# Routed pairs 0 to 3 taken from the counts of 24 attention tiles and placed behind the last output projection, with a third masked score bank in tiles 0 to 11

### What is the reference?

```python
def block(x):                                   # x: (2, 2048, 256)
    h = layernorm(x)
    q, k = rope(h @ Wq.T), rope(h @ Wk.T)       # 16 heads of 16
    v = h @ Wv.T
    q, k = elu(q) + 1, elu(k) + 1
    # causal linear attention, position t:
    #   num = q_t @ sum_{s<=t} k_s v_s^T ,  den = max(q_t . sum_{s<=t} k_s, 1e-6)
    x = x + (num / den) @ Wo.T
    xn = rms_norm(layernorm(x), norm_scale)
    scores = xn @ w_router.T                    # 8 experts
    top, idx = top_k(scores, 2)
    w = softmax(top)
    for j in range(2):                          # of expert e = idx[j]
        u, gate = split(xn @ w_up[e].T)         # 512 and 512
        y_j = (u * silu(gate)) @ w_down[e].T
    return x + w[0] * y_0 + w[1] * y_1 + layernorm(x)
```

### Which lines change?

Pairs 0 to 3 are planned from counts that exist once 24 tiles are ranked: only full tiles of an expert's region that are already scattered can be taken, and 24 tiles always hold eight of them in pairs. `early_counts`, `early_cums`, `early_places` and `early_tables` compute the first 8 table entries beside attention tiles 27 and 28; the full tables, for the remaining entries, are computed beside pairs 1 and 2. Pair 0 is loaded and transposed while the last attention tile runs, and its first products stand behind `output_projection(tiles - 1)`. The last tile's statistics, ranks and scatter, the pad rows and the last eight weight pieces (twelve before) stand among pairs 0 to 3; attention tiles 30 and 31 take two pieces each. The 26 products with no use are gone. In tiles 0 to 11, score bank 1 is masked by VectorE, where ScalarE copied it behind a mask product of TensorE.

```diff
-WARM, WARM_MORE = 20, 6
+EARLY_PAIRS = 4
...
-        for k in range(tiles - 2 - FIRST_SPLIT):
+        for k in range(tiles - FIRST_SPLIT):
             splits_at.append(splits_at[-1] + 2)
         def masked_banks(n):
 
-            return [2, 3] if n < FIRST_SPLIT else [3]
+            return [1, 2, 3] if n < FIRST_SPLIT else [3]
...
+        early = 2 * EARLY_PAIRS
+        counted = 3 * XRING
+        assert early == experts and counted - 1 in group_end_at
+        assert counted * P >= (experts - 1) * (2 * P - 1) + EARLY_PAIRS * 2 * P
+        counted_group = group_of[counted - 1] + 1
+        counted_at = group_starts[counted_group] + group_sizes[counted_group] + 1
+        up_first, down_first = up_pieces - 2 * KC, down_pieces - 2
+        split_order = list(range(up_first)) + list(range(up_pieces, up_pieces + down_first))
+        split_order += list(range(up_first, up_pieces)) + list(range(up_pieces + down_first, up_pieces + down_pieces))
+        late_pieces = split_order[splits_at[-1]:]
+        assert len(late_pieces) == 8 and late_pieces[1] == up_pieces + down_first - 1
...
+        def late_pieces_of(t):
+
+            return late_pieces[2 * t:2 * t + 2] if isinstance(t, int) and 1 <= t < EARLY_PAIRS else []
...
-            for n in range(0, tiles + 1):
-                step(n)
-            store_pads(sp, range(0, PADS_SP))
-            step(tiles + 1)
-            sp.wait_ge(table_ready, 1)
-            first_start = sp.value_load(start_u[0:1, 0:1], min_val=0, max_val=pad_region - 2 * P)
-            sp.wait_ge(pads_stored, 16 * (experts + 1))
-            for u in range(XRING):
-                sp.wait_ge(scattered[u], 32 * (tiles // XRING))
...
+            for n in range(0, tiles - 2):
+                step(n)
+            sp.wait_ge(table_ready, 3)
+            sp.wait_ge(rot_ready, tiles)
+            for u in range(XRING):
+                sp.wait_ge(scattered[u], 32 * (counted // XRING))
+            load_pair(0, 0)
+            load_pair(1, 1)
+            step(tiles - 2)
+            step(tiles - 1)
+            load_pair(2, 0)
+            step(tiles)
+            step(tiles + 1)
+            load_pair(3, 1)
+            store_pads(sp)
+            sp.wait_ge(table_ready, 6)
+            sp.wait_ge(pads_stored, 16 * (experts + 1))
+            for u in range(XRING):
+                sp.wait_ge(scattered[u], 32 * (tiles // XRING))
+
+            body = EARLY_PAIRS
...
+            for n in range(-3, tiles):
+                step(n)
+            act.wait_ge(phi_ready, tiles)
+            pair_rows_high(0, 0)
+            step(tiles)
+            gap_exp(len(group_sizes) - 1)
+            nc.scalar.activation(unread[:, :], minus_half, ACT.Silu)
+
+            def first_pair():
+                pair_rows_high(1, 1)
+                pair_gate(0, 0, 0)
+                pair_hidden_high(0, 0, 0)
+                second_norm(tiles - 1)
+                pair_gate(0, 0, 1)
+                for p in late_pieces[0:2]:
+                    high_piece(p)
+                pair_hidden_high(0, 0, 1)
...
+            def early_counts():
+
+                dve.wait_ge(ranks_psum, counted_group + 1)
+                dve.wait_ge(counts_psum, 1)
+                nc.vector.tensor_copy(padded_u[:, :], ps_v[:, COUNTS:COUNTS + experts]).then_inc(table_step, 1)
+                done[0] += 1
+
+            def early_cums():
+
+                dve.wait_ge(edges_set, 7)
+                dve.wait_ge(table_step, done[0])
+                link(nc.vector.tensor_scalar(ntiles[:, 0, :], padded_u[:, :], P.bit_length() - 1, 0xFFFE,
+                                             ALU.logical_shift_right, ALU.bitwise_and))
+                link(nc.vector.tensor_tensor(cum_prod[:, 0, :, :], low_tri.rearrange("p (e f) -> p e f", e=experts),
+                                             ntiles[:, 0, :].unsqueeze(1).to_broadcast([P, experts, experts]), ALU.mult))
+
+            def early_places():
+
+                nc.vector.tensor_scalar(early_next, ntiles[:, 0, :], -float(P), float(region), ALU.mult,
+                                        ALU.add).then_inc(table_step, 1)
+                done[0] += 1
+                link(nc.vector.tensor_reduce(early_cum, cum_prod[:, 0, :, :], AX_X, ALU.add))
+                nc.vector.tensor_scalar(early_taken[:, 1:experts + 1], early_cum, float(early), None,
+                                        ALU.min).then_inc(table_step, 1)
+                done[0] += 1
+                link(nc.vector.tensor_tensor(early_past, early_cum.unsqueeze(1).to_broadcast([P, experts, experts]),
+                                             expert_iota.unsqueeze(2).to_broadcast([P, experts, experts]), ALU.is_le))
+                nc.vector.tensor_tensor(early_takes, early_taken[:, 1:experts + 2], early_taken[:, 0:experts + 1],
+                                        ALU.subtract).then_inc(table_step, 1)
+                done[0] += 1
+                link(nc.vector.tensor_tensor(early_jumps, early_past,
+                                             early_next.unsqueeze(1).to_broadcast([P, experts, experts]), ALU.mult))
+
+            def early_tables():
+
+                front = slice(0, HALF)
+                nc.vector.tensor_reduce(expert_f[:, 0:early], early_past, AX_X, ALU.add).then_inc(table_ready, 1)
+                link(nc.vector.tensor_reduce(early_start, early_jumps, AX_X, ALU.add))
+                nc.vector.scalar_tensor_tensor(start_u[:, 0:early], expert_iota, float(P), early_start, ALU.mult,
+                                               ALU.add).then_inc(table_ready, 1)
+                dve.wait_ge(table_ready, 1)
+                nc.vector.tensor_copy(expert_u[:, 0:early], expert_f[:, 0:early]).then_inc(table_ready, 1)
+                nc.vector.tensor_scalar(most_taken, early_taken[:, 1:experts + 1], float(paired - early), None,
+                                        ALU.add).then_inc(table_step, 1)
+                nc.vector.tensor_scalar(behind_early, early_takes[:, 1:experts + 1], float(P), float(region), ALU.mult,
+                                        ALU.add).then_inc(table_step, 1)
+                nc.vector.tensor_scalar(next_region[front, 0:1], early_takes[front, 0:1], float(P), None,
+                                        ALU.mult).then_inc(table_step, 1)
+                done[0] += 3
...
+                if n == counted_at:
+                    early_counts()
...
+                if n == counted_at:
+                    early_cums()
+                if n == counted_at + 1:
+                    early_tables()
...
+            last = len(group_sizes) - 1
+
+            def last_tile():
+
+                shifts(tiles - 2)
+                rank_products(last - 1)
+                gaps(last - 1)
+                rank_sums(last - 1)
+                places(last - 1)
+                residual(tiles - 1)
+                top_values(tiles - 1)
+                stats_second(tiles - 1)
+                moments_second(tiles - 1)
+                variances(tiles)
+                top_experts(tiles - 1)
+                weights_of(last - 1)
+                one_hots(last)
+                member_rows(last)
+                shifts(tiles - 1)
+                gaps(last)
+                for p in low_pieces_of(tiles):
+                    low_piece(p)
+
+            def first_pair():
+                pair_rows_low(1, 1)
+                pair_hidden(0, 0, 0)
+                pair_hidden_low(0, 0, 0)
+                pair_hidden(0, 0, 1)
+                rank_products(last)
+                rank_sums(last)
+                take_counts()
+                places(last)
+                weights_of(last)
+                for p in late_pieces[0:2]:
+                    low_piece(p)
+                pair_hidden_low(0, 0, 1)
+
             def pair_step(t, q):
                 b = q % 2
+                if isinstance(t, int) and t < 1:
+                    if t == 0:
+                        first_pair()
+                    return
+                second, third = [isinstance(t, int) and t == k for k in (1, 2)]
                 if alive_pair(t):
-                    dve.wait_ge(pair_loaded[b], 8 * (t - b) + 16)
-                    for i in range(2):
-                        row_weights(2 * t + i, 2 * t + i, 2 * b + i, 2 * q + i, t - 3)
+                    pair_weights(t, b, q)
+                    if second:
+                        tile_counts()
                     pair_hidden(t, b, 0)
                 if alive_pair(t + 1):
                     pair_rows_low(t + 1, 1 - b)
                 if alive_pair(t):
                     pair_hidden_low(t, b, 0)
+                    if second:
+                        tile_tables()
+                    if third:
+                        spread_tables()
                     pair_hidden(t, b, 1)
                     pair_hidden_low(t, b, 1)
-                for p in late_lows(t):
+                for p in late_pieces_of(t):
                     low_piece(p)
```

(125 more changed lines are left out.)

59 lines of the change are left out of this document (33 added, 26 removed).

### Where does the old version spend its time?

One profiled execution on the slowest core, in us unless ns is written; L12 is line 12 of the kernel. 1 busy time (PEld: TensorE's weight loads), 2 busy tenths in 40 slices (PEclk: granted clock), 3 DMA queues, 4 the chain that ended last, 5 costly groups with the idle time before them and its releaser, 6 DMA issues. The chain is left out here.

```text
span 649.5 us, 17630 instructions
## 1 busy us (share of the span) xinstructions
PE 606.9 (93%) x5186; PEld 459.2 (71%) x5187; DVE 479.7 (74%) x1524; ACT 351.9 (54%) x733; POOL 338.0 (52%) x353
## 2 busy tenths in 40 slices
PE   5999999999999899998399999999999999999991
PEld 2667666676666566666269889988999899766660
DVE  4778879899999999997877666666666666555650
ACT  1688877677876777776563333333333333233430
POOL 2554677777787877785603333333333333333332
PEclk9999999999999999999789999999999999999996
DMA  7756631222213212110422444344434334333322
GB/s 231 276 188 236 240 103 57 69 83 82 70 55 102 83 57 83 59 51 28 165 56 51 67 68 65 65 65 65 66 65 65 65 65 68 51 66 59 55 30 24
DMA packets 42835, 56.80 MB, mean 87 GB/s; under 512 B 5488, under 2 KB 38128, under 8 KB 41744
## 3 DMA queue, kind: packets, MB, share of 16 engines
q0 software_dynamic: 13344, 17.97, 16.2%
q1 hardware_dynamic: 25168, 23.78, 12.9%
q10 hardware_dynamic: 4256, 14.21, 6.1%
HBM read 32.59 MB, written 23.35 MB: 86 GB/s over the span
## 5 line engine op out<-in xcount | busy, mean ns | idle before, releaser
L1559 POOL DMA_INDIRECT out<-attn,token_of x71 | 110.6, 1558 | 210.6 <-DVE attn L1358 155.0
L1892 PE MATMUL bank<-v_pad,up_sb 128*128 128x256 f16 x1344 | 155.6, 273 | 0.2 <-DVE v_pad L1367 0.2
L1892 PEld LDWEIGHTS bank<-v_pad,up_sb 128*128 x1344 | 131.2, 98 | 15.8 <-issue 0.7
L1510 POOL DMA_INDIRECT routed_rows<-rows,slot_of x64 | 68.1, 1064 | 16.5 <-issue 15.7
L788 ACT ACTIVATE q_work<-bank,unscale 128x512 f32<-128x512 f32 x56 | 38.4, 686 | 69.4 <-PE bank L1892 69.3
L1374 DVE SCALAR_TENSOR_TENSOR attn<-bank,hid_scale,q_work 128x512 f32<-128x512 f32 x56 | 42.0, 751 | 45.5 <-PE bank L1892 45.5
L1858 PE MATMUL bank<-down_sb,phi 128*128 x448 | 75.1, 273 | 0.1
L1594 PE MATMUL bank<-wqk_sb,xT 128*128 128x512 f32 x128 | 63.1, 616 | 1.4 <-DVE rot_parts L938 1.4
L716 ACT ACTIVATE attn<-bank 128x512 f32<-128x512 f32 x84 | 44.5, 597 | 34.7 <-PE bank L1670 34.7
L1858 PE MATMUL bank<-down_small,xT 128*128 x224 | 61.1, 273 | 0.0
L794 ACT ACTIVATE phi<-attn 128x512 f16<-128x512 f32 x56 | 35.1, 626 | 42.0 <-DVE attn L1374 42.0
(11 more groups left out here) (192 smaller groups left out, 1309.5 us busy)
## 6 DMA issues: line engine op xcount, KB each, us to landing
up_sb<-w_up ACTq DMA_DIRECT2D x8, 1024.0 KB, 5.0
rot_parts<-routed_rows SPq DMA_DIRECT2D x28, 260.0 KB, 3.3
xin<-x SPq DMA_DIRECT2D x32, 128.0 KB, 2.3
xT<-x_t SPq DMA_DIRECT2D x32, 128.0 KB, 3.0
down_sb<-w_down ACTq DMA_DIRECT2D x8, 512.0 KB, 6.6
out<-acc SPq DMA_DIRECT2D x32, 128.0 KB, 2.3
rot_parts<-routed_rows SPq DMA_DIRECT2D x15, 130.0 KB, 2.2
out<-attn,token_of POOLq DMA_INDIRECT x71, 3.9
```

What stands on the lines that cost most here:

```text
L1510: pool.indirect_dma_start(out=routed_rows[:, :], out_offset=bass.IndirectOffsetOnAxis(ap=slot_of[:, u, k:k + 1], axis=0), in_=rows[:, u, : ...
L1559: pool.indirect_dma_start(out=out[:, :], out_offset=bass.IndirectOffsetOnAxis(ap=token_of[:, w, :], axis=0), in_=y[:, u, :], in_offset=Non ...
L1892: last = nc.tensor.matmul(dst[:, q * 2 * P:(q + 1) * 2 * P], w[:, part * PIECE + n0:part * PIECE + n0 + P], rows_T[:, b, c, :], start=c == ...
```

### What were the times without the change?

| what | before |
|---|---|
| time, median of 3 runs | 651.62 us |
| profiled execution: time / span of the trace | 651.35 us / 649.5 us |
| TensorE busy | 606.9 us (93%) |
| VectorE busy | 479.7 us (74%) |
| ScalarE busy | 351.9 us (54%) |
| GpSimd busy | 338.0 us (52%) |
| ScalarE copy of a score bank, 128x512 (L716), 84 of them | 597 ns each |
| VectorE mask of a score bank, 128x512 (L920) | 0.68 us each |
| ScalarE load of the Silu table (L775) | 1.28 us |
| VectorE from the first table step to the last (L1135 to L1188), with the last tile's ranks between | 315.83 to 321.84 us |

### Faster or slower?

The edit hardly moved the run time (+0.41%).

The changed kernel takes 653.67 us (median of 4 runs, 653.32 to 653.72) against 651.18 us before (4 runs). The ratio is 1.0041 with a 95% interval of 1.0023 to 1.0059: slower by 0.4%. The profiled execution took 653.63 us, with a span of 651.8 us.

What follows compares the result with a forecast made beforehand. The prediction took TensorE to set the pace in tiles 0 to 11 and to stand 18.3 us between the stages. It summed -18.3 + 5 + 1.5 + 2 - 2 = -11.8 us to 639.8 us, range 635.5 to 645.5.

Steps and rivals of the forecast that it cites:

- The step of the forecast that failed: Attention tiles 0 to 11: TensorE sets the pace, VectorE has 13 us spare; a third masked bank gains about 2 us.
- The removal: Between last output projection and pair 0's first product: 18.3 us go when pair 0 starts directly behind the projection.
- The cost in the first pairs: Pairs 0 to 3: about 13 us of moved VectorE work and the Silu load give 5 us of new TensorE waits.
- clock and table products: TensorE: 1.5 us added for a reduced clock and the table products.
- The load of the table: Before pair 0's gate: ScalarE must load the Silu table, 1.3 us, counted towards 5 us of new TensorE waits.
- The early counts: Late attention tiles, VectorE busy 66 of 68 us: early counts and four more weight pieces cost about 2 us.
- one way to a slower kernel: Attention: VectorE sets the pace, 12 us; pairs' waits reach 10 us; ends at 655 us; chance of slower 0.04.

### Why was the prediction wrong?

The forecast was 639.8 us, 11.8 us faster. The kernel came out at 653.67 us, 2.5 us slower than before.

**The main cause of the slowdown is the third mask of the tiles 0 to 11.** With this part alone put into the kernel before, the time rose from 650.71 to 656.3 us (+5.6); with it alone taken out of the changed kernel, the time fell from 653.67 to 650.23 us, level with before. The step of the forecast that failed: VectorE had 13 us to spare in 70 us of these tiles, so the mask was to cost nothing, and TensorE, which set the pace, was to gain 0.2 us a tile, 2 us in all. Measured were 5.7 us lost. The gain on TensorE is real (one mask product takes 0.38 us where two took 0.59). But beside TensorE's own work, which filled 98% of the time, ran a ring of nearly the same length: scores, masks, attention products, ScalarE's copy of their result and its queue, the next scores. Even before the change, the scores of an early tile waited 0.17 us for ScalarE. The mask, 0.68 us, went into that ring behind a mask that already stood there, and the tiles went from 9.06 to 9.54 us on the mean while VectorE stood still 14% of the time. With the same three masks in an order without a standstill between them, the tiles took 9.27 us and the kernel 650.23 us. So 3.2 of the 5.7 us came from the order in which VectorE did its work and not from the amount of it; the other 2.5 us stayed with the third mask in the ring.

**The removal was sized rightly.** From the start of the last output projection to the first product of pair 0 there were 19.48 us and now are 1.09, so 18.4 us went; 18.3 were forecast.

**The cost in the first pairs was mis-sized: 5 us of waits and 1.5 us for clock and table products forecast, 11.8 us measured.** The forecast added up VectorE's work, set it against the time of four pairs and took 5 us of waits from it. But VectorE was busy for only 34.1 of the 45.0 us from pair 0's first product to pair 5's transposes (33.21 us before). What cost most was two points of order where pair 4 begins. TensorE waited 2.26 us at the loop entry for weight pieces that pair 4 first needs at its down products. And it waited 2.15 us for pair 4's rows, whose load stood behind eight pad stores (8.41 us on SyncE's queue) and the full tables. Behind the wait of 2.26 us 17 products ran at a clock of 0.51 for 3.1 us. With the mask part undone and the wait for the weight pieces moved to where they are needed, the kernel took 646.79 us; with three pad stores on another queue and the tables spread earlier as well, 642.44 us. So these two points held 7.8 us by the medians (6.4 us in the traces, where the 45.0 us became 38.6), and without them and the third mask the change is worth 8.6 us. The other 5.4 us of the 11.8 stay. The trace shows among them 1.98 us for pair 0's hidden rows (ScalarE's gate stands behind the last tile's exponentials and the load of the Silu table, 1.28 us), 0.85 us for its low part, and the table products. The load of the table and the table products were named in the forecast; no run took any of these away.

**The early counts were mis-sized: 2 us forecast, 3.7 us from tile 26 to 28 measured, and 0.4 us behind.** A block of linked small steps stood on VectorE ahead of the residual that frees a bank for TensorE's key sums; TensorE waited 2.09 us, and then its clock fell. Moved to the end of the step, with two masks in both kernels, the block cost 1.7 us less in tiles 26 to 28. By the medians the kernel gained 0.95 us, too little to be told from the spread of the runs.

**The forecast named one way to a slower kernel**, nearly as it came: 12 us in the attention tiles (10.3 measured) and 10 us of waits in the pairs (11.8 measured, with the slow products), ending at 655 us. A slower kernel was given 4 chances in 100. In the early tiles the cause was put down to VectorE setting the pace, where it was a ring that no engine fills.

Open is the tail: from the last transposes to the end of the span the changed kernel is 1.6 us shorter, with the same work. In the other traces this piece is between 24.8 and 26.7 us, so it looks like spread; no run tested it.

### What carries over to other kernels?

An engine that is 98% busy doesn't prove that the others have room: look for waits of 0.1 or 0.2 us on it, for they can show a second ring of about the same length. What was added to that ring here, 0.68 us, was paid with 0.5 us a tile, though its engines had idle time. When work moves behind the point where the next stage starts, check every wait at the new stage's entry for its first true reader, and every transfer for what stands ahead of it on its queue; here two such points held 7.8 us, nearly as much as the change was worth without them (8.6 us). Short standstills of TensorE cost more than their length where the clock falls behind them: the same 32 attention products took 1.80 us instead of 1.08.

### What did the runs show of the hardware?

The clock of TensorE fell behind some standstills of about 2 us and not behind others. Stretches of the changed kernel around its wait of 2.09 us, and behind the waits of 1.98, 2.15 and 2.26 us:

```profile
281.00:283.00 2.00, 0.24 (x1) 0.27 (x2) 1.86 (x9) 2.00 (x5) 0.11 (x1) 1.00 0.00 0
283.00:285.00 2.00, 2.00 (x12) 1.85 (x11) 1.66 (x9) 1.12 (x3) 1.05 (x2) 0.72 0.02 4
285.00:287.00 2.00, 2.00 (x28) 1.70 (x31) 1.90 (x6) 0.16 (x1) 1.48 (x3) 0.50 0.00 0
...
331.90:335.00 3.10, 3.10 (x28) 2.67 (x29) 1.71 (x5) 3.10 (x7) 0.00 (x0) 1.00 0.14 48
...
356.25:358.00 1.75, 1.75 (x16) 1.62 (x17) 1.68 (x8) 0.92 (x2) 1.39 (x1) 1.00 0.04 9
...
365.75:368.87 3.12, 3.12 (x17) 2.28 (x15) 0.00 (x0) 0.69 (x1) 2.11 (x2) 0.51 0.72 127
```

The granted clock of 0.50 is the level of 1.2 GHz of the two, 1.2 and 2.4 GHz. TensorE was in standstill shortly before each fall, and it ran products without a gap before the clock rose again. Behind the standstills of 1.98 us (ended at 331.89) and 2.15 us (ended at 356.25) the clock stayed at 1.00, so the length alone doesn't decide it. The page "TensorE: Matmul & The Clock Gate" of the Trainium skill, section "What's actually happening", says that the low rate is the default and that activity releases it; the two levels in these rows and the order of events agree.

A small VectorE instruction took as long as a GpSimd instruction beside it still ran. A `tensor_scalar` on 128x8 elements took 1.01 us at 280.13, where the same kind of step takes 0.17 us elsewhere, while GpSimd's sum of the rotated parts ran until 281.12:

```profile
280.13 1.01 DVE L1187 TENSOR_SCALAR wo_rows<-wo_rows 128x8 f32<-128x8 f32 x1
```

```profile
279.86 1.26 POOL L1564 TENSOR_TENSOR rot<-rot_parts 128x512 f32<-128x512 f32 x1 [1.24 <-DVE rot_parts L971]
```

Both end within 0.02 us of each other. The page "Advanced Engine Details and Errata" of the Trainium skill, section "Mode Summary", says that VectorE's second SBUF port is shared with GpSimd, and that GpSimd instructions and VectorE instructions in a mode with two ports block each other. This pair of rows agrees, at a cost of 0.8 us inside the block of linked steps. With the block moved to the end of its step, the same instruction took 0.61 us (278.75 to 279.36) and ended 0.03 us behind another GpSimd instruction.

From the end of VectorE's last weight piece (363.44 us), for which TensorE waited at the loop entry, to TensorE's first product (364.69 us) it took 1.25 us. In the kernel without the third mask it was 1.29 us (356.66 to 357.95).
